# One-hots of two graph convolutions, made in halves of four slots

### What is the reference?

```python
x = x + _L0_gnn_ref(...); x = x + _L0_ffn_ref(...)     # attention over heads, chosen-token FFN
# layer 1 (and, with other weights, layer 2)
h = layernorm(x) @ W
msg = h[src] * (dinv[src] * dinv[dst])[:, None]
x = x + relu(segment_sum(msg, dst, num_segments=n) + b)
x = x + _L1_ffn_ref(layernorm(x))    # softmax over 8 heads x 64 slices, then slice attention
# layer 2: same convolution, then a mixture of 8 experts, 2 chosen per node
x = x + _L3_gnn_ref(...); x = x + _L3_ffn_ref(...)     # GAT, routed FFN, layer norm
```

### What was edited?

The one-hot of a group is made by two instructions of four slots instead of one of eight. The first half of the next group's one-hot stays where it was, ahead of the first pair of additions of a group. The second half comes behind the second pair of additions and the work that follows it, directly ahead of the third pair. TensorE waits for each half before the pair that needs it, and each half waits for the four slots whose place it takes. Group 0's halves are both made before the loop.

```diff
@@ pair (TensorE)
                 if n % GRP == 0:
                     pe.wait_ge(sem(f"slot_in{q}"), landed_before(st) + 16 * GRP * (n // BODY + 1))
-                    pe.wait_ge(sem(f"{st}_oh"), n // GRP + 1)
+                if n % (GRP // 2) == 0:
+                    pe.wait_ge(sem(f"{st}_oh"), n // (GRP // 2) + 1)
@@ onehot (VectorE)
-            def onehot(st, g):
+            def onehot(st, g, half):
                 oh = OH if st == "a1" else OHB
-                v.wait_ge(sem(f"{st}_mm"), BODY + max(0, (g - 1) * GRP))
-                v.tensor_tensor(oh[:, g % 2 * GRP * P:(g % 2 + 1) * GRP * P].rearrange("p (k n) -> p k n", k=GRP),
-                                IOTA[:, :].unsqueeze(1).to_broadcast([P, GRP, P]),
-                                DREL[:, g * GRP:(g + 1) * GRP].unsqueeze(2).to_broadcast([P, GRP, P]), ALU.is_equal).then_inc(sem(f"{st}_oh"), 1)
+                k0, n0 = g % 2 * GRP + half * GRP // 2, g * GRP + half * GRP // 2
+                v.wait_ge(sem(f"{st}_mm"), BODY + max(0, n0 + GRP // 2 - 2 * GRP))
+                v.tensor_tensor(oh[:, k0 * P:(k0 + GRP // 2) * P].rearrange("p (k n) -> p k n", k=GRP // 2),
+                                IOTA[:, :].unsqueeze(1).to_broadcast([P, GRP // 2, P]),
+                                DREL[:, n0:n0 + GRP // 2].unsqueeze(2).to_broadcast([P, GRP // 2, P]), ALU.is_equal).then_inc(sem(f"{st}_oh"), 1)
@@ first convolution (the second is changed alike, behind probabilities(two))
-            onehot("a1", 0)
+            onehot("a1", 0, 0)
+            onehot("a1", 0, 1)
             for g in range(LONG):
...
                     if g + 1 < GROUPS:
-                        onehot("a1", g + 1)
+                        onehot("a1", g + 1, 0)
                     v.load(slot_rows, WROW[0:1, n0:n0 + GRP])
                     add_pair("a1", n0)
...
                 for j, t in softened:
                     shift(STEPS[j][t])
                 if g < GROUPS:
+                    if g + 1 < GROUPS:
+                        onehot("a1", g + 1, 1)
                     add_pair("a1", n0 + 4)
```

More of the change, by code:

```diff
@@ L1866, in last_stats @@
                     v.bn_stats(ST6[:, ds(c * 6, 6)], xtile(c)).then_inc(sem("bn"), 1)
-            onehot("a2", 0)
+            onehot("a2", 0, 0)
+            onehot("a2", 0, 1)
             for g in range(LONG):
@@ L1873, in _ @@
                     if g + 1 < GROUPS:
-                        onehot("a2", g + 1)
+                        onehot("a2", g + 1, 0)
                     v.load(slot_rows, WROW[0:1, n0:n0 + GRP])
@@ L1895, in _ @@
                 if g < GROUPS:
+                    if g + 1 < GROUPS:
+                        onehot("a2", g + 1, 1)
                     add_pair("a2", n0 + 4)
```

### Where does the old version spend its time?

How to read it: one execution, slowest core, us unless ns; L and a number is a source line. 1 busy time by engine, 2 the same in 40 slices (tenths; PEclk the granted TensorE clock), 3 DMA queues, 4 the chain that set the end, 5 groups by cost and what they waited for, 6 DMA issues and landing times.

```text
span 2691.3 us, 35987 instructions
## 1 busy us (share of the span) xinstructions
PE 2136.2 (79%) x10738; PEld 1591.7 (59%) x10739; DVE 1693.5 (63%) x4622; ACT 559.4 (21%) x1123; POOL 1376.8 (51%) x1352
## 2 busy tenths in 40 slices
PE   3579975777777766834999989996999999983997
PEld 3457764444444433623878777775777777761776
DVE  5775355656666653565777767766777777775343
ACT  3523310111111120020323322332111111110331
POOL 7211017777777710027777777701777777752000
PEclk9789987989999985876999989998788888886999
DMA  6200033344434413055555555502333333331000
GB/s 192 62 25 11 1 89 103 109 117 113 116 108 113 113 33 109 1 171 155 151 148 149 149 150 148 147 1 67 105 106 106 106 105 105 106 83 35 10 19 19
DMA packets 118628, 252.70 MB, mean 94 GB/s; under 512 B 35507, under 2 KB 61485, under 8 KB 118494
## 3 DMA queue, kind: packets, MB, share of 16 engines
q0 software_dynamic: 70816, 206.43, 27.9%
q1 hardware_dynamic: 44462, 44.67, 5.3%
q10 hardware_dynamic: 3216, 0.01, 0.1%
HBM read 229.33 MB, written 21.43 MB: 93 GB/s over the span
## 4 chain that ended last, share of the span: by engine, by line
PE 47%; DVE 19%; POOL 15%; issue 11%; ACT 3%; DMA 2%; DVEq 2%; SPq 0%; ACTq 0%; POOLq 0%
POOL BIG L449 14%; PE PB L792 5%; DVE ACC L1580 5%; PE PB L781 4%; PE PB L905 4%; PE PB L588 3%; PE PB L555 3%; PE PB L640 3%; PE PB L637 3%; PE PB L684 3%; PE PB L543 3%; PE PB L488 2%; PE PB L582 2%; PE PB L472 1%; PE PB L746 1%
## 5 line engine op out<-in xcount | busy, mean ns | idle before, releaser
L449 POOL DMA_INDIRECT BIG<-table,SRCI x832 | 843.8, 1014 | 505.4 <-DMA table<-ACC 252.6
L449 POOL DMA_INDIRECT BIG<-parts,SRCI x416 | 430.9, 1036 | 363.7 <-DMA parts<-BIG 237.2
L1580 DVE TENSOR_TENSOR ACC<-ACC,PB 128x256 f32 x832 | 349.2, 420 | 328.3 <-PE PB L637 160.9
L905 PE MATMUL PB<-BIG,WA 128*128 128x264 f32 x832 | 333.0, 501 | 27.9 <-DVE BIG L1979 23.8
L637 PE MATMUL PB<-BIG,OH 128*128 128x256 f32 x832 | 245.3, 423 | 82.4 <-DVE ACC L1580 48.0
L640 PE MATMUL PB<-BIG,OH 128*128 128x256 bf16 x1248 | 181.8, 288 | 73.0 <-DMA BIG<-parts,SRCI 62.7
L637 PEld LDWEIGHTS PB<-BIG,OH 128*128 128x128 f32 x832 | 151.5, 203 | 113.3 <-DVE ACC L1580 57.3
L640 PEld LDWEIGHTS PB<-BIG,OH 128*128 128x128 bf16 x1248 | 124.2, 103 | 132.2 <-DMA BIG<-parts,SRCI 35.1
L781 PE MATMUL PB<-XT,WA 128*128 128x256 f32 (+1 forms) x832 | 198.5, 388 | 0.6 <-ACT HT L1117 0.6
L2009 DVE TENSOR_TENSOR ACC<-ACC,PB 128x264 f32 x416 | 175.8, 423 | 35.9 <-PE PB L905 23.9
L792 PE MATMUL PB<-WB,HT 128*128 128x256 f32 x800 | 189.7, 381 | 0.1
(11 more groups left out here) (440 smaller groups left out, 3354.3 us busy)
## 6 DMA issues: line engine op xcount, KB each, us to landing
BIG<-table,SRCI POOLq DMA_INDIRECT x832
BIG<-parts,SRCI POOLq DMA_INDIRECT x416
table<-ACC SPq DMA_DIRECT2D x10, 660.0 KB, 3.4
swtab<-HT SPq DMA_DIRECT2D x25, 256.0 KB, 2.5
BIG<-swtab SPq DMA_DIRECT2D x25, 256.0 KB, 4.0
parts<-BIG SPq DMA_DIRECT2D x5, 960.0 KB, 4.1
X<-in_x SPq DMA_DIRECT2D x1, 3072.0 KB
out<-X SPq DMA_DIRECT2D x4, 640.0 KB
```

The lines of the kernel that those rows point to most:

```text
L449: g.indirect_dma_start(out=ring[:, k * width:(k + 1) * width], out_offset=None, in_=rows, in_offset=bass.IndirectOffsetOnAxis(ap=SRCI[:, n ...
L905: pe.matmul(PB[k % 4][:, 0:ROW], OH4[:, (q * GRP + k) * P:(q * GRP + k + 1) * P], G[:, (q * GRP + k) * ROW:(q * GRP + k + 1) * ROW], start ...
L1580: v.tensor_tensor(dst, dst, bank[:, k % 2 * D:(k % 2 + 1) * D], ALU.add).then_inc(sem(f"{st}_acc"), 1)
```

### How fast was the old version?

| | |
|---|---|
| median of 3 runs | 2700.56 us (2688.34 to 2706.78) |
| the profiled execution | 2693.04 us, span 2691.3 us |
| TensorE matmul, weight load busy | 2136.2 us (79%), 1591.7 us (59%) |
| VectorE busy | 1693.5 us (63%) |
| GpSimd busy | 1376.8 us (51%) |
| ScalarE busy | 559.4 us (21%) |
| chain that ended last | PE 47%, DVE 19%, POOL 15%, issue 11% |
| one-hots (line 1569) | 104 of them, 126.3 us busy, first at 407.1, last at 1757.2 us |

### What was predicted before the run?

What counts was where VectorE has time to spare, with TensorE setting most of the second convolution's pace. The sum was 2700.6 + 13 (first convolution) - 4 (second), about 2710 us; range 2688 to 2734 us.

### Did it help?

Slower: a run takes 0.75% more time than it did.

The changed kernel takes 2720.26 us in the median (2713.42 to 2725.04), against 2700.56 us before (2688.34 to 2710.43): ratio 1.0075, 95% interval 1.0055 to 1.0094. It is 19.7 us slower. The profiled executions have spans of 2718.2 and 2691.3 us; the one of before lies some 7 us under its median, so the traces differ by more than the medians.

The account below looks back on a forecast made before the run.

Parts of the forecast that it names:

- The half is on the path in 22 groups, +13 us: First convolution, softmax groups: the second half behind the shift adds 0.61 us to the path, twice a step, 22 times: +13 us.
- the way to a clear loss: TensorE's idle before the first token matmuls grows from 1.93 us; four slow from 1.98 to 3.52 us: about 2727 us; slower 0.17.
- The first two groups of a step come to zero: First convolution: the group that starts a step gets 0.61 us more, the group behind it gives that back; sum zero.
- The second convolution, -4 us: Group with the last experts: half the one-hot ahead of the weighted sum, 0.6 us, may be saved some ten times: -4 us.
- The split itself was priced at nothing: Both convolutions: a one-hot of 1.22 us becomes halves of about 0.61 us each; the sum has no term for splitting.
- A half was estimated at 0.61 us: VectorE, both convolutions: a one-hot holds it for 1.22 us, so each half should take about 0.61 us, by estimate.

### Why was the prediction right in direction and short in size?

The changed kernel is 19.7 us slower, where about 10 us were forecast. The main cause is shown: the second half of the one-hot, made behind the shift (where the maximum is subtracted) of a softmax group (the two groups of each four in which VectorE does the softmax of a tile), lengthens VectorE's stretch to the normalised weights, and TensorE pays for that twice, by the wait and by the clock of the token matmuls, which use those weights. With both halves at the front of every group the kernel took 2707.4 us, and with the second half behind the shift in the 22 softmax groups alone 2733.4 us. With it moved behind the normalisation there, all else as in the changed kernel, it took 2688.1 us instead of 2720.3 us.

- **The half is on the path in 22 groups, +13 us: right.** TensorE's wait for the weights went from 74.6 to 88.7 us, 0.64 us each. With TensorE kept at full clock by small matmuls of zeros in its wait, a softmax group still took 0.72 us (first tile) or 0.51 us (second tile) longer than a group of the kernel before at full clock: 13.5 us in 22.
- **TensorE's clock was kept out of the sum: the step that failed.** The forecast had it as the way to a clear loss, 1.5 us in each of 11 steps. It came, and was left out of the sum of 2710 us. Before, 2 of the 11 first tiles' fours of token matmuls (four of 128x512 f32 for one tile) took more than 2.2 us; after, behind 2.65 us of wait instead of 1.93 us, 7 of 11 did, at a granted clock of 0.55 in the one that was read. The second tile's fours, all slow before, went from 39.6 to 40.6 us in all, and the low clock reached further into the column sums behind them (24.7 to 30.2 us over both tiles). Together with the transposes behind them, the same matmuls took 15.7 us longer, about as much as the path. With the wait filled by 58 pairs of small matmuls a step the same order of work took 2672.7 us instead of 2720.3 us, and no four was slow.
- **The first two groups of a step come to zero: nearly.** The second was to give back the 0.61 us that the first gets. Eleven first groups took 100.0 us before and 102.7 us after, eleven second groups 90.7 and 90.4 us: 2.4 us more, little of it given back. With both halves at the front the first groups took 102.2 us, so this comes with the split rather than with the place.
- **The second convolution, -4 us: borne out, but not by one pair of executions.** Half of a one-hot, 0.6 us, was to be saved in some ten steps, ahead of a sum that TensorE waits for. A step in which no group ran at the lower clock took 43.1 us before and 42.4 us after (medians of its four groups added), about the 0.6 us that were forecast. The whole went from 562.3 to 560.9 us only: the second group of a step, 11.1 us at full clock, took 12.7 us or more in 4 of 11 steps before and in 5 of 11 after, at a granted clock of 0.51 in the one that was read. The other profiled executions show that a single pair says little here: with whole one-hots in this convolution, and small matmuls in the first alone, it took 568.2 us, and in the three others with moved second halves 557.8 to 559.3 us. By the means of two and of four executions that is 6 us less.
- **The split itself was priced at nothing.** With both halves at the front it cost 8 us (2707.4 against 2699.0 us), in the trace mostly within the second convolution: 576.4 us against 562.3 us. There that second group took 12.7 us or more in 8 of 11 steps. Moving the second halves behind the second pair gave this back in the changed kernel (560.9 us). That the forecast of this convolution came near, with two larger terms of opposite sign in it, is in part luck.

In the two traces then: +28.5 us in the softmax groups, about half of it the path and half the clock, and little else.

The Trainium skill, "TensorE: Matmul & The Clock Gate", "Part 1: The HAM clock gate", says that the throttled clock is the default and that activity releases it; the trace agrees, with a granted 1.00 while small matmuls filled the wait and 0.55 behind a bare wait of 2.65 us. By the section "HAM oscillation — how this bites in real kernels" of that page of the Trainium skill, a loop whose every turn has a wait long enough to bring the clock down starts every turn at the lower clock. The trace agrees for the second tiles, of which 11 of 11 fours were slow behind waits of about 5.4 us; of the first tiles' fours 7 of 11 were.

A half was estimated at 0.61 us. It takes 0.69 us for 512 elements, where a whole one-hot takes 1.22 us for 1024, but the next instruction starts 0.60 us behind its start, and this is what the path pays. The Trainium skill, "VectorE: DVE Perf Modes", gives 0.96 GHz (Specifications) and one result a cycle (Mode 1x); by that 512 elements are an estimated 0.533 us. The trace agrees: 512 elements more took 0.53 us more.

Left open: which waits let the clock fall. Behind the same 2.65 us, 4 of 11 fours kept the upper clock, and behind 2.0 us left bare by a partial filling 6 of 11 did not, where the kernel before, with 1.93 us, had 2 of 11 slow. The length of the wait alone does not decide. Nor is it settled why the version with the half behind the normalisation is 11 us faster than the kernel before. Its second convolution took 559.0 us, against 562.3 and 568.2 us in the two executions with whole one-hots there; but the profiled spans of the two versions, 2692.3 and 2691.3 us, do not show the difference of the medians, and the rest was not traced to a cause.

### What carries over to other kernels?

An instruction that hides behind another engine's work is free where it stands; before half of it is moved, look at what that engine waits for at the new place. A delay of 0.6 us on an engine that makes TensorE wait costs the 0.6 us and may cost the clock of the matmuls behind it as well, so a forecast should put the second price into the sum and not only into the risk. Where such a wait cannot be shortened, small matmuls that fill nearly all of it may be worth more than the order of the other engine's work: here they took 48 us off the changed kernel, and the order had cost 20 us.

### What was not expected of the hardware?

With a wait that is 0.7 us longer (1.93 to 2.65 us) the slow fours of matmuls (the four of one tile) went from 2 to 7 of 11, six of the seven 1.3 to 1.7 us longer than a fast one. Filling a wait in part did not hold the clock of the changed kernel: with 2.0 and 3.1 us of bare wait left 13 of 22 fours were slow, with 0.87 and 0.67 us none. On the kernel before, the same filling left 1.26 us before the first tiles, with 0 of 11 slow, and 2.61 us before the second, with 9 of 11 slow. And a four took as much as 3.78 us, with the column sums behind it still at the low clock, 1.86 us a pair instead of 1.02 us.
